# Graph layer and mixture of experts: router logits made in the dense net, row lists in batches of ten, one expert converted in the routing

## The diff under test

The logits move from `route` into `nodes_finish`: the raw rows of `k.acc` are transposed and multiplied with `k.wr` in each step, and the router's weights have their column means taken off in `setup`, so that the mean of a row drops out. In `route` ScalarE makes `xn` in place of VectorE. The flags are laid out with the ten tiles of a batch innermost, all operands in bf16. `FIXED` goes from 2 to 1: two matrices instead of four are converted there, the first of them fetched first in the queue. TensorE's loop over the dense steps is unrolled.

```diff
-FIXED = 2
+FIXED = 1
+LIST = 10
@@ setup @@
+            dve.wait_ge(s_found, found_router)
+            nc.vector.scalar_tensor_tensor(out=k.wr[:], in0=ps_s[:, 2 * P:2 * P + EXP].unsqueeze(1).to_broadcast([P, KT, EXP]),
+                                           scalar=-1.0 / D, in1=k.wr[:], op0=ALU.mult, op1=ALU.add)
...
+                    for kt in range(KT):
+                        m = nc.tensor.matmul(ps_s[:, 2 * P:2 * P + EXP], k.ones[:], k.wr[:, kt, :], start=(kt == 0),
+                                             stop=(kt == KT - 1))
@@ feed_forward, pe_program @@
-        looped = ((n if narrow_from is None else narrow_from) - 2) // 2
+        looped = 0 if narrow_from is None else (narrow_from - 2) // 2
@@ nodes_finish @@
+        def turn_rows(pe, t):
+            pe.wait_ge(f.s_y, t + 1)
+            after(pe, s_xt, t - 1)
+            for kt in range(KT):
+                m = nc.tensor.transpose(ps_t[t % 2][:, kt, :], k.acc[:, t, kt * P:(kt + 1) * P], k.ident[:])
+            m.then_inc(s_turned, 1)
+        def logits(pe, t):
+            pe.wait_ge(s_xt, t + 1)
+            for kt in range(KT):
+                m = nc.tensor.matmul(ps_l[:, t, :], xt_t[:, t % 2, kt, :], k.wr[:, kt, :], start=(kt == 0), stop=(kt == KT - 1))
+            m.then_inc(s_logit, 1)
+        def rows_out(act, t):
+            act.wait_ge(s_turned, t + 1)
+            after(act, s_logit, t - 1)
+            nc.scalar.copy(xt_t[:, t % 2], ps_t[t % 2][:]).then_inc(s_xt, 1)
...
+            if second and i >= 3:
+                logits(pe, i - 3)
+            if second and i >= 2:
+                turn_rows(pe, i - 2)
...
             f.pe(pe)
+            logits(pe, TILES - 3)
+            turn_rows(pe, TILES - 2)
+            turn_rows(pe, TILES - 1)
+            logits(pe, TILES - 2)
+            logits(pe, TILES - 1)
...
             finished(TILES - 1)
+            dve.wait_ge(s_logit, TILES)
+            nc.vector.tensor_copy(k.logit[:], ps_l[:])
@@ route, SyncE @@
+            fetch(k, a, sp, 0)
             sp.dma_start(br[:], row_on_all(a.e_br)).then_inc(s_small, 16)
...
-            for u in range(AHEAD):
+            for u in range(1, AHEAD):
                 fetch(k, a, sp, u)
...
-            sp.wait_ge(k.s_hi, SPARE_RAW)
+            sp.wait_ge(k.s_hi, AHEAD)
             sp.wait_ge(s_perm, 1)
@@ route, ScalarE @@
-            for i in range(TILES):
-                out(i)
-                if i in (3, 7, 11, 15):
-                    high(nc, k, act, i // 4)
+            high(nc, k, act, 0)
+            act.wait_ge(s_shift, 1)
+            for i in range(TILES):
+                if i == CHUNK:
+                    high(nc, k, act, 1)
+                nc.scalar.activation(xn[:, i, :], k.acc[:, i, :], ACT.Identity, scale=rstd[:, 1, i:i + 1],
+                                     bias=shift[:, i:i + 1]).then_inc(s_xn, 1)
+            act.wait_ge(s_exp_in, 1)
+            nc.scalar.activation(best[:, 2, :], best[:, 2, :], ACT.Exp).then_inc(s_exp, 1)
             for u in range(AHEAD, AHEAD + SPARE_RAW):
                 high(nc, k, act, u)
@@ route, VectorE @@
-            for i in range(TILES):
-                nc.vector.tensor_scalar(xn[:, i, :], k.acc[:, i, :], mean[:, i:i + 1], rstd[:, 1, i:i + 1],
-                                        ALU.subtract, ALU.mult).then_inc(s_xn, 1)
-            for u in range(AHEAD):
-                low(nc, k, dve, u)
...
-            dve.wait_ge(s_logit, TILES)
...
+            low(nc, k, dve, 0)
             dve.wait_ge(s_cols, 1)
...
-            for c in range(TILES * TOPK // CHUNK):
+            for c in range(TILES * TOPK // LIST):
...
+                at = flags[:, c % 2]
+                where, by_n, by_p = at[:, 0:P], at[:, P:P + SUBS], at[:, P + SUBS:]
+                nc.vector.tensor_tensor(where, to_low[:], low_n[:, some].unsqueeze(1).to_broadcast([P, P, LIST]), ALU.is_equal)
...
             link(nc.vector.tensor_copy(k.words[:], word_f[:]))
+            low(nc, k, dve, 1)
```

More of the change, by code:

```diff
@@ L177, in raw_sem @@
 def raw_sem(k, u):
-    return (k.s_raw[u], 16) if u < AHEAD else (k.s_raw[(u - AHEAD) % SPARE_RAW], 32 + 16 * ((u - AHEAD) // SPARE_RAW))
+    if u < AHEAD:
+        return k.s_raw[u], 16
+    turn, at = divmod(u - AHEAD, SPARE_RAW)
+    return k.s_raw[at], (32 if at < AHEAD else 16) + 16 * turn
 def fetch(k, a, sp, u):
@@ L276, in setup @@
         made_edges, made_starts, made_maxima, made_diagonal = range(1, 5)
-        found_items, found_turned, found_maxima = range(1, 4)
+        found_router, found_items, found_turned, found_maxima = range(1, 5)
         def chunk(c):
@@ L386, in _ @@
             scaled(0)
-            dve.wait_ge(s_cols, 32)
+            dve.wait_ge(s_cols, 48)
             nc.vector.tensor_scalar(g1c[:, 0, :], g1c[:, 0, :], 2.0, None, ALU.mult).then_inc(s_doubled, 1)
@@ L480, in _ @@
                 act.dma_start(g1c[:, n, :], cols(v)).then_inc(s_cols, 16)
+            act.dma_start(k.wr[:], a.e_Wr.rearrange("(k p) e -> p k e", p=P)).then_inc(s_cols, 16)
             def rooted(c):
@@ L541, in _ @@
                     m.then_inc(s_edge_t, 1)
+                    pe.wait_ge(s_cols, 48)
+                    for kt in range(KT):
+                        m = nc.tensor.matmul(ps_s[:, 2 * P:2 * P + EXP], k.ones[:], k.wr[:, kt, :], start=(kt == 0),
+                                             stop=(kt == KT - 1))
+                    m.then_inc(s_found, 1)
                     nc.tensor.matmul(ps_s[0:TILES, 0:GROUPS], edge_f[0:GROUPS, 1, 0:1].to_broadcast([GROUPS, TILES]),
@@ L1276, in pe_program @@
             steps(i, 1, 2)
-        looped = ((n if narrow_from is None else narrow_from) - 2) // 2
-        with pe.Fori((head - 1) // 2, looped) as m:
-            steps(m * 2 + 1, 1, 2)
-        for i in range(2 * looped + 1, n - 1, 2):
+        looped = 0 if narrow_from is None else (narrow_from - 2) // 2
+        if looped:
+            with pe.Fori((head - 1) // 2, looped) as m:
+                steps(m * 2 + 1, 1, 2)
+        for i in range(2 * looped + 1 if looped else head, n - 1, 2):
             steps(i, 1, min(2, n - 1 - i))
@@ L1394, in nodes_finish @@
         s_var, s_root, s_norm, s_acc = (sem("f_" + n) for n in ("var", "root", "norm", "acc"))
+        xt_t = sb("l_xt", [P, 2, KT, P])
+        ps_t = [ps(f"l_ps_t{i}", [P, KT, P]) for i in range(2)]
+        ps_l = ps("l_ps_l", [P, TILES, EXP])
+        s_turned, s_xt, s_logit = (sem("l_" + n) for n in ("turned", "xt", "logit"))
+        def turn_rows(pe, t):
[13 more added lines that the diff above has]
+            nc.scalar.copy(xt_t[:, t % 2], ps_t[t % 2][:]).then_inc(s_xt, 1)
         def landed(pe, i, par):
@@ L1400, in ready @@
         def ready(pe, i, second, _):
-            if second and isinstance(i, int) and i == 0:
+            if second and i == 0:
                 pe.wait_ge(s_w2l, 1)
+            if second and i >= 3:
+                logits(pe, i - 3)
+            if second and i >= 2:
+                turn_rows(pe, i - 2)
         f = feed_forward(nc, sb, ps, sem, TILES, 1, "g", ACT.Gelu_apprx_tanh, lambda eng, _: (w, w, w), lambda eng, _: b1, xin,
-                         landed, None, None, 3, ready)
+                         landed, None, None, TILES - 2, ready)
         f.ident = k.ident[:]
@@ L1426, in at_step @@
             def at_step(i):
+                if i >= 4:
+                    rows_out(act, i - 4)
                 for c in range(len(batches)):
@@ L1433, in _ @@
             f.act(act, at_step)
+            for t in range(TILES - 4, TILES):
+                rows_out(act, t)
         @block.vector
@@ L1532, in route @@
         k.raw = [k.w2[:, EXP - AHEAD + u].rearrange("p n b d -> p (n b d)").bitcast(F32) for u in range(AHEAD)]
-        wr = sb("wr", [P, KT, EXP])
         br = sb("br", [P, EXP])
@@ L1537, in route @@
         var, root, half, rstd = (sb("r_" + n, [P, 2, TILES]) for n in ("var", "root", "half", "rstd"))
-        back = sb("r_back", [P, TILES])
+        shift = sb("r_shift", [P, TILES])
         xn = k.w1[:, XN_EXPERT:EXP].rearrange("p e n k b m -> p (e n k b m)").bitcast(F32)[:, 0:TILES * D].rearrange(
             "p (t d) -> p t d", d=D)
[L1541 to L1546, removed]
+        flags = sb("r_flags", [P, 2, P + 2 * SUBS, LIST], BF16)
+        to_low, to_high = (sb("r_" + n, [P, v, LIST], BF16) for n, v in (("to_low", P), ("to_high", SUBS)))
+        logit = k.logit
+        eq, enc, o1, o2, both, rank = (
+            sb("r_" + n, [P, TILES, EXP]) for n in ("eq", "enc", "o1", "o2", "both", "rank"))
         total, incl = eq, logit
@@ L1568, in route @@
         place_i, low_i, high_i = (sb(n, [P, TOPK, TILES], I32) for n in ("place_i", "low_i", "high_i"))
-        low_f, high_f = (sb(n, [P, TOPK, TILES]) for n in ("low_f", "high_f"))
-        number = sb("number", [P, TOPK * TILES])
+        low_f, high_f = (sb(n, [P, TOPK, TILES], BF16) for n in ("low_f", "high_f"))
+        number = sb("number", [P, TOPK * TILES], BF16)
```

(56 more changed lines are left out.)

## The program it belongs to

```python
x = x + gnn(layernorm(x), edges) + mix(layernorm(x))   # ends in gelu_tanh(out @ ffn_w1 + b1) @ ffn_w2 + b2
xt = layernorm(x)                                       # 3125 x 256
logits = xt @ Wr + br                                   # 3125 x 8
top_p, top_idx = top_k(softmax(logits), 2)
weights = top_p / top_p.sum(-1)
xn = (xt - mean(xt)) * rsqrt(var(xt) + eps)
h = gelu((xn * ln_g[e] + ln_b[e]) @ W1[e] + b1[e])      # W1[e] 256 x 1024
y = h @ W2[e] + b2[e]                                   # only for the two chosen e
out = x + sum(weights * y)
```

## Where the time went without the edit

| | us |
|---|---|
| median of 3 runs (lowest to highest) | 1199.55 (1199.35 to 1200.07) |
| the profiled execution's own time / its span | 1192.73 / 1191.0 |
| last matmul of the dense net starts | 757.73 |
| first VectorE work of `route` starts | 759.49 |
| list of row numbers (`token_i`) made | 836.52 |
| first work of `experts` (PE) starts | 842.29 |
| from 858 on: PE without a gap up to | 1119 |

### Its profile

One profiled execution on the slowest core, in us unless ns is written; L12 is line 12 of the kernel. 1 busy time (PEld: TensorE's weight loads), 2 busy tenths in 40 slices (PEclk: granted clock), 3 DMA queues, 4 the chain that ended last, 5 costly groups with the idle time before them and its releaser, 6 DMA issues. The chain is left out here.

```text
span 1191.0 us, 29930 instructions
## 1 busy us (share of the span) xinstructions
PE 951.1 (80%) x8264; PEld 806.3 (68%) x8265; DVE 828.1 (70%) x1841; ACT 655.8 (55%) x1828; POOL 657.9 (55%) x627
## 2 busy tenths in 40 slices
PE   5818888898777777767769999771599999999993
PEld 3507777677565655545558899771498998998882
DVE  5548787676777767787889888749788555555551
ACT  4526767677576755645556666432386445444541
POOL 2057777777677776776780000000588777776631
PEclk9859999999889988998889999755699999999997
DMA  5445555555555565654400000372374323322324
GB/s 162 146 118 157 157 159 152 161 161 159 148 152 147 158 193 145 195 145 135 111 2 1 1 0 1 133 255 106 134 224 118 55 50 50 46 45 44 46 33 122
DMA packets 77003, 134.72 MB, mean 113 GB/s; under 512 B 15266, under 2 KB 47212, under 8 KB 76704
## 3 DMA queue, kind: packets, MB, share of 16 engines
q0 software_dynamic: 31360, 67.73, 23.8%
q1 hardware_dynamic: 43104, 62.92, 16.5%
q10 hardware_dynamic: 2416, 2.62, 0.7%
HBM read 114.94 MB, written 21.49 MB: 115 GB/s over the span
## 5 line engine op out<-in xcount | busy, mean ns | idle before, releaser
L736 POOL DMA_INDIRECT rows<-table,src_i x384 | 374.0, 974 | 140.0 <-issue 111.9
L1106 PE MATMUL ps_sum<-wx,sel 128*128 128x264 f32 x976 | 270.2, 424 | 84.1 <-DVE wx L810 83.6
L1106 PEld LDWEIGHTS ps_sum<-wx,sel 128*128 128x128 f32 x976 | 189.9, 205 | 132.2 <-DVE wx L810 101.7
L984 ACT ACTIVATE sel<-iota_n,dst_e 128x128 f32 x488 | 155.7, 392 | 188.7 <-PE ps_sum L1106 168.5
L810 DVE TENSOR_TENSOR wx<-rows,ps_am 128x1024 f32<-128x1024 f32 x122 | 148.4, 1217 | 43.1 <-ACT ps_am L993 40.8
L1297 ACT ACTIVATE e_hf<-e_ps_h,e_b 128x256 f32<-128x256 f32 (+1 forms) x256 | 93.3, 446 | 135.0 <-PE e_ps_h L1244 134.7
L1244 PE MATMUL e_ps_h<-e_xh,w 128*128 128x256 bf16 (+1 forms) x1024 | 153.8, 264 | 3.2 <-DVE e_xl L1324 3.0
L1258 PE MATMUL e_ps_y<-w,e_hh 128*128 x896 | 148.5, 273 | 0.5 <-issue 0.2
L1937 POOL DMA_INDIRECT sums<-e_y,dest_i x56 | 98.6, 1760 | 65.9 <-DVE e_y L2006 52.3
L209 POOL DMA_INDIRECT xin_rows<-tokens,token_i x56 | 74.8, 1335 | 96.7 <-DVE token_i L1835 77.1
L1258 PE MATMUL e_ps_y<-w,e_hl 128*128 x448 | 122.1, 273 | 0.0
(11 more groups left out here) (403 smaller groups left out, 1923.3 us busy)
## 6 DMA issues: line engine op xcount, KB each, us to landing
dst_all<-dst_f SPq DMA_DIRECT2D x98, 256.0 KB, 3.4
acc<-in_L_ffn_W_dram SPq DMA_DIRECT2D x12, 1024.0 KB, 5.5
rows<-table,src_i POOLq DMA_INDIRECT x392
w<-in_L_ffn_W_dram SPq DMA_DIRECT2D x4, 1024.0 KB, 11.4
tokens<-w SPq DMA_DIRECT2D x5, 640.0 KB, 9.1
sums<-acc SPq DMA_DIRECT2D x1, 3200.0 KB, 15.2
table<-agg SPq DMA_DIRECT2D x4, 660.0 KB, 4.3
acc<-in_x_dram SPq DMA_DIRECT2D x4, 640.0 KB, 9.1
```

What stands on the lines that cost most here:

```text
L736: nc.gpsimd.indirect_dma_start(rows[:, slot, j, :], None, k.table, bass.IndirectOffsetOnAxis(ap=k.src_i[:, j, g:g + 1], axis=0)).then_inc( ...
L984: m = nc.scalar.activation(sel[:, i % RING, j, :], k.iota_n[:, bass.ds(b * P, P)], ACT.Abs, scale=-1.0, bias=k.dst_e[:, j, bass.ds(g, 1)])
L1106: m = nc.tensor.matmul(ps_sum[i % 2][:], sel[:, s, j, :], wx[:, s, j, :], start=(j == 0), stop=(j == JG - 1))
```

## A guess before measuring

TensorE was taken to limit the dense net and VectorE's chain, waiting for logits, the routing. Routing about -33 us and dense net +14.5 gave -18.5, with doubt about the flag rate -16.5: 1183 us, range 1176 to 1191.

## On the chip

New time over old: 0.9854, so faster.

The changed kernel takes 1184.59 us (median of 4, 1176.45 to 1188.69) against 1199.81 us for the kernel before in the same comparison (median of 4, 1199.35 to 1202.1). By the medians that is 15.2 us faster. The ratio on record is 0.9854, 95% interval 0.9818 to 0.989, which is 13 to 22 us; it is not the quotient of the two medians, which is 0.9873 and lies inside the interval. The profiled execution of the changed kernel took 1188.69 us, its span is 1186.9 us.

A forecast was written before the change was run, and what follows sets the result against it.

The forecast's parts named there:

- the tail and the setup: Dense net: 1.5 us for the last tile's transpose, copy and product, plus 0.5 us in the setup.
- the gaps: Dense net: early gaps of TensorE take some 2 us off the +14.5 us of 25 tiles.
- The way to a slower kernel that the forecast named: Dense net tiles cost 1.17 us in full (+29), flags keep the old rate (routing -28): 1203 us; slower: 0.04.
- the terms listed for it: Routing: logits 30 us earlier, low-part conversions +1 and +2.3, flag batches -8; sum given as about -33.
- when the bias row lands: Routing: VectorE's chain goes on once the bias row lands behind one weight matrix, near 766.5, 30 us earlier.
- The prediction had them end together: Routing's end: later fetches move from 819 to about 794; their three conversions end near 808, together with VectorE.
- the 8 us forecast: Routing flags: ten narrow batches at 1.9 us become five wide at about 2.1: -8, at the old rate -3.
- The row that this was taken from: Routing on VectorE before: the 16-bit row, 0.31 us for 280 elements, against 0.83 us for 640.
- the two more matrices hide beside the steps: Experts: two more matrices to convert beside their steps, expected to hide; no time added.
- a doubt about the rate of the flags: Routing flags: part of the doubt about their rate turns the summed -18.5 us into -16.5.

## Review

### Why the prediction was right, and where its steps missed

**The main cause.** The kernel got faster because the choice of experts no longer waits for a series of things that do not belong to it. Before, the logits' transposes and products ran in the routing with TensorE at half clock (granted 0.50), and VectorE read them 36.9 us after the routing's start; now it reads them after 9.5 us, and the routing takes 54.6 us instead of 82.8. Two moves make this together: the logits are made in the dense net, and the normalised rows and most low parts no longer stand ahead of them on VectorE. With the logits moved into the dense net alone, in the kernel before, the time was 1198.68 us against 1199.41 (ratio 1.0002): the chain then waited for the normalised rows (8.17 us) and four low parts (8.89 us) on VectorE and read the logits after 21.3 us. With everything changed but the logits left in the routing it was 1193.41 us (ratio 0.9972). With both it is 1184.59 us (ratio 0.9854, against 1199.81 us). So the two together give more than the sum of each alone; how much each of the things taken out of VectorE's chain counts for was not measured apart.

**The cost in the dense net.** Predicted: 0.58 us a tile at full clock, 14.5 us with the tail and the setup, as TensorE is the limit there. Measured: the stage grew by 12.9 us. That is near the sum, but two terms were off against each other. A late step went from 5.52 to 6.19 us, so a tile costs 0.67 us there and not 0.58; over the 14 steps after the first, where TensorE had gaps before, the growth was 3.4 us, 0.24 a step. So the gaps hid some 5 us and not 2, an estimate from 25 tiles at 0.67 us. The last tile's transpose, copy and product added 1.4 us, where 1.5 was summed. The way to a slower kernel that the forecast named, a tile at its full 1.17 us, did not come. The 0.5 us for the setup is not seen: the first gather from the table begins at 62.8 us in the kernel before and between 62.4 and 64.1 us in the five profiles with the new setup. TensorE as the limit of the stage holds; the size of the sum, 1.6 us too high, is partly luck.

**The routing.** Predicted: 33 us shorter (the terms listed for it add up to 34.7). Measured: 28.2 us. Three things were missed, and a fourth came as forecast but was worth nothing.
- The logits were expected to be read when the bias row lands, about 7 us after the start. They were read after 9.5 us, for a reason that the prediction did not have: GpSimd made two tables for the new flag layout at that moment (4.18 and 1.88 us), and two `tensor_scalar` instructions of VectorE, 0.18 us each before, took 3.53 and 1.81 us, each until a table was done. With the tables made later both took 0.18 us, and the logits were read when the bias row landed, 5.6 us after the start. The Trainium skill, "SBUF — State Buffer", section "Who interferes with whom", has this rule: a `tensor_scalar` in a mode that uses both ports and a GpSimd instruction exclude each other for the whole instruction, while an instruction with two inputs in SBUF contends only with a GpSimd instruction that reads. The traces agree in both parts: the first stalled instruction ends at 783.55, the table at 783.52, and the two-operand instructions beside the later tables kept 0.37 us.
- ScalarE's normalised rows took 9.94 us for 20, 0.50 each, where nothing had been counted for them. They moved the store of the rows and with it the store of the sums, so that the late fetches started at 819.00, 40.1 us after the routing's start, and not some 34.5 us after it. Part of that was the tables again: with them made later the fetches started 37.4 us after the start. That the rest is ScalarE's rows is argued from the order in the queue and was not tested.
- So the end of the routing was set by ScalarE: its last conversion ended at 833.15, VectorE was done at 829.83. The prediction had them end together.
- The five wide flag batches do go at the 16-bit rate, as forecast: 1280 elements in 0.82 us against 640 in 0.83, and a wide batch takes 1.99 us where 2.1 was forecast. The row that this was taken from (0.31 us for 280 elements) gives 2.1 only with a fixed part in each instruction, which the forecast did not state; scaled by size alone it gives some 3.3. The Trainium skill, "VectorE: DVE Perf Modes", section "What auto-detection actually checks", says that two-source instructions double their rate when every tensor is 16-bit with unit step; the trace agrees. From the first batch to the reading of their result it was 14.8 us against 21.94, so 7.1 of the 8 us forecast. But this was no gain of the kernel: with the old lists back the routing took 54.7 us against 54.6, as the tables go too and the end passes back to VectorE. And it moved the limit of the last batches to TensorE, which VectorE waited for 2.35 us at the end.

**The experts.** Predicted: the two more matrices hide beside the steps. The profiled executions differ by 4.7 us there, about 4 us of it in one gather of rows, shown here by the chain of waits of the changed kernel:

```profile
845.64 7.45 DMA xin_rows<-tokens,token_i
853.13 1.12 PE e_ps_x L1243 x4
```

and of the kernel before:

```profile
854.47 3.42 DMA xin_rows<-tokens,token_i
857.93 0.66 PE e_ps_x L1230 x4
```

This is not the extra matrices: the kernel before with the logits alone, which has none of them, also took 6.80 us for that gather, and the changed kernel with the old lists, which has them, 3.31. Nor do the two matrices cost anything elsewhere: the stage took 348.9 and 349.8 us in two of the kernels that have them (the one with the logits back in the routing, the one with the old lists) against 348.7 before. So this step holds. What makes the gather long in some executions stays open.

The forecast was 16.5 us of gain, the measured gain is 15.2 us (interval of the ratio 0.9818 to 0.989). That they lie so near is partly luck: the routing gave 5 us less and the dense net cost nearly 2 us less than summed, 2 us had been taken off for a doubt about the rate of the flags that did not come true, and single executions differ by 10 us.

### What to carry to other kernels

Work that is taken out of a series is worth only what the next item in the series leaves. Here moving the input alone gave nothing, emptying the chain alone 0.3 to 0.5%, and both 1.3 to 1.5%: do both together. The same TensorE work was cheaper here in a stage that holds the full clock (0.67 us a tile in its late steps) than in one at half clock (1.17), even though TensorE is the limit of that stage. When a chain is shortened by tens of us, look for what ends second (here fetches behind a store, then conversions), and look at what helpers the new layout needs and when they run.

### What the runs showed of the hardware that was not expected

- GpSimd's iota of 1280 bf16 elements a partition takes 4.18 us, of 560 elements 1.88 us: 3.3 ns an element. While it runs, a `tensor_scalar` of VectorE on 25 elements waits for its end (3.53 us instead of 0.18), and a `tensor_tensor` on 200 elements does not (0.37 us in both).
- TensorE's weight load of 128x128 bf16 with elements that lie ten apart takes 0.18 us against 0.08 us for adjacent ones, at the same granted clock of 0.50. The products with them, whose other operand lies ten apart too, take 0.22 us against 0.13; which of the two operands sets the pace was not tested. The Trainium skill, "SBUF — State Buffer", section "Door 1: The DMA port swizzle", says that reads of the memory keep full bandwidth with at least two hits in a line of 16 bytes, so with up to 8 bf16 elements from one to the next; the trace, with ten, agrees in that it is slower.
- ScalarE's scale and shift of 256 float32 elements from SBUF takes 0.50 us in a row of 20.
